# Up projections of a top-1 expert layer: full-precision matmuls replaced by three single-pass products, on eight cores of a Trainium2

## The chip, the cores and the metric

The kernel runs on 8 cores of one Trainium2 chip. Each core has one of the 8 sequences (512 tokens of 128 features) and all the weights; the cores exchange nothing. The metric is the device time in microseconds of the slowest core, as the median of the runs shown. A profiled execution is one run more, with its own time.

Engines: PE is TensorE (PEld its weight loads), DVE is VectorE, ACT is ScalarE, POOL is GpSimd, SP is SyncE. Each works off its own queue in order, and they wait for each other through semaphores.

## The reference, cut to what matters

Two layers. The first multiplies a state-space branch with a gate; the gate holds attention with 16 heads and an expert layer with 8 experts in 4 groups, of which one expert per token counts. The change lies in the up projections of these 8 experts.

```python
# first layer
xn = layernorm(x)
s = ssm(xn)                              # in_proj, conv of 4 taps, gate, scan, out_proj
y = xn + mha(xn)                         # 16 heads of 8
x1 = layernorm(y) * ln1_g + ln1_b
gp = softmax(x1 @ w_group); ep = softmax(x1 @ w_expert)     # top group, top expert in it
h = relu(einsum('td,edf->etf', x1, w1) + b1)                # 8 experts, 128 -> 256
moe = einsum('te,etd->td', combine, einsum('etf,efd->etd', h, w2) + b2)
x = x + s * silu(layernorm(x1 + moe))
# second layer
xn = layernorm(x)
s = linear_attention(xn)
g = top-3 of 15 geglu experts (xn) + a shared geglu expert (xn)
return x + s * silu(g)
```

## The kernel before

The order of work is written out by hand. Every engine runs the same loop over steps `s` from 0 to `END`, and tables say what each step holds. Tokens come in two halves `h` of 256 (`SH`). The first 64 steps make the attention's maxima (PE L441, DVE L935); 16 steps behind them run the scores (PE L459), the exponentials (ACT L754) and, in steps of their own, the weighted sums (PE L471). GpSimd has no loop: its work stands in a hand-written list, in which `shift_pieces(n)`, `heads(n)`, `shifted(n)` (L1293 to L1317) serve item `n` of the attention, eight steps each.

`post_at` is the way from a half's attention output to its expert layer. Its steps start at `POST0[h]` and are ordered by `POST_AT`: projection, residual, `rstd1` (GpSimd, L1270 and L1272), `z` (DVE L922), its transposition `turn2` (PE L418), `x1` (ACT L787, which writes `x1T`), `logits`, `group` to `comb` (a chain of some fourteen small DVE instructions, L993 to L1020, with two exponentials on ACT, L790 and L793, between them).

`MOE0[h]` lists the steps at which the eight up projections of half `h` run (`expert_up`, PE L548); the down projection of an expert (`expert_down`, PE L561) follows 3 steps (`DOWN0`) later, and the weighted sum (`add_expert`, DVE L1041) with it. ACT puts bias and relu between up and down (`expert`, L804). For the second half `x1` is step 92, `logits` 93, `group` 94, `gexp` 95, `expert` 96, `eexp` 97, and the first up is step 97, the second 99, the first down 100.

`SPLIT1` are nine steps, 78 to 94, at which the up weights of the second layer's experts are split already into rounded parts (ACT L894) and rests (DVE L1248). The second layer's `unit_up` (PE L658 to L660) multiplies with these: high by high, high by low, low by high, each a single pass of type `float32r`. `unit_down` is L673, in full precision.

After the second half's `z`, GpSimd runs `residual(1)` (L1375 and L1377) and then waits for the statistics of the first half's sum (`rsqrt(2, ...)`, L1270). The scalings of the second layer's down weights by `mult` (`scale_down`, L1322, and L1370 for the shared expert) stand in its list behind `shifted(3)`, `shifted(4)` and `shifted(5)`; the first `unit_up` waits for all three (`scaled1`).

Of the kernel before, what the change touches and what calls it, by code (L numbers as in the profile page):

```python
# [12 lines left out]
F32 = mybir.dt.float32  # L13
# [43 lines left out]
TAP = 3  # L57
SECOND = 4
# [88 lines left out]
def build(nc, d, out):  # L147
    with ExitStack() as ctx:
# [3 lines left out]
        def sem(name):  # L152
            return ctx.enter_context(nc.semaphore(name))

        def flat(ap):
            return ap.rearrange("p a n -> p (a n)")
# [10 lines left out]
        w1 = sb("w1", [P, E0, F0])  # L167
# [7 lines left out]
        sfc2 = sb("sfc2", [P, 2, P])  # L175
        ident = sb("ident", [P, P])
# [42 lines left out]
        x1T = sb("x1T", [P, H, SH])  # L219
        gl = sb("gl", [P, TH, G0 + E0])  # L220
# [22 lines left out]
        bias1 = sb("bias1", [P, T, P])  # L243
        lqT = sb("lqT", [P, S])
        lk = sb("lk", [P, T, P])
# [4 lines left out]
        l_on = sb("l_on", [P, T, P])  # L250
        l_oT = sb("l_oT", [P, S])
        s1 = sb("s1", [P, T, P])
# [31 lines left out]
        xnb_made = sem("xnb_made")  # L284
        qm_made, qx_made = sem("qm_made"), sem("qx_made")
# [36 lines left out]

        def tiles(ap):
            return ap.rearrange("p (t n) -> p t n", n=P)
# [89 lines left out]
        def _(pe):  # L414
# [118 lines left out]
            def expert_up(h, e):  # L533

                k = h * E0 + e
                if e == 0:
                    pe.wait_ge(gb.read, gb.full(f"turn2_{h}"))
                if k == 0:
                    pe.wait_ge(w_moe0, 16 * 2)
                    pe.wait_ge(ga.read, ga.full("s_turn"))  # L540
                if k == EARLY:
                    pe.wait_ge(exp_done, ITEMS * NI)
                if 1 <= k < EARLY:
                    pe.wait_ge(z_sb, 2 * k)
                if k >= EARLY + 2:
                    pe.wait_ge(z_sb, 2 * (k - 1))
                for c in range(2):
                    mm = pe.matmul(ps_z(k)[:, SH * c:SH * (c + 1)], w1[:, e, c * P:(c + 1) * P], x1T[:, h, :], start=True, stop=True)  # L548
                mm.then_inc(z_made, 1)
# [186 lines left out]
        def _(act):  # L736
# [43 lines left out]
            def post_at(h, p):  # L780
# [4 lines left out]
                if p == POST_AT["x1"]:  # L785
                    act.wait_ge(gb.made, gb.full(f"turn2_{h}"))
                    a.activation(x1T[:, h, :], ps_b[:, 0:SH], ACT.Identity, bias=col("ln1_b"), scale=col("ln1_g")).then_inc(gb.read, 1)  # L787
                if p == POST_AT["gexp"]:
                    act.wait_ge(c.sem, c.after("gsub"))
                    a.activation(g4[:, 1], g4[:, 0], ACT.Exp).then_inc(c.sem, 1)  # L790
# [78 lines left out]
            for s in range(END):  # L869
# [14 lines left out]
                for h in range(H):  # L884
                    post_at(h, post_step(h, s))
                if s == SPLIT1[0]:
                    act.wait_ge(ga.read, ga.full("k3"))
                    act.wait_ge(gb.read, gb.full("q3"))
                    act.wait_ge(w_ffn1, 16 * 4)
                    a.copy(stack_a[:, 0, :], sfc1[:]).then_inc(fc1_hi, 1)  # L890
# [17 lines left out]
        def _(dve):  # L908
# [60 lines left out]
            def post_at(h, p):  # L969
# [15 lines left out]
                if p == POST_AT["z"]:  # L985
# [3 lines left out]
                    normal(z1, r1, 1, TH * h, TH).then_inc(c.sem, 1)  # L989
                if p == POST_AT["group"]:  # L990
# [273 lines left out]
        def _(pool):  # L1264
# [54 lines left out]

            def scale_down(lo, hi):  # L1320
# [40 lines left out]
            pool.wait_ge(w_ffn1, 16 * 4)  # L1361
            scale_down(0, E1 // 2)
# [3 lines left out]
            scale_down(E1 // 2, E1)  # L1366
# [3 lines left out]
            p.tensor_tensor(sfc2[:], sfc2[:], wide("s_mult", 2).unsqueeze(2).broadcast_to([P, 2, P]), ALU.mult).then_inc(scaled1, 1)  # L1370
# [10 lines left out]
            shifted(6)  # L1381
            residual(0)
# [3 lines left out]
            residual(1)  # L1386
            pool.wait_ge(consts.sem, consts.after("m8v"))
# [104 lines left out]
```

## Time and profile before

| | us |
|---|---|
| median of 3 runs | 199.72 (198.68 to 200.1) |
| the profiled execution | 199.35 |
| its span (slowest core) | 197.6 |
| spans of the eight cores | 193.7 to 197.6 |
| PE busy | 167.9 (85%) |
| DVE busy | 138.4 (70%) |
| ACT busy | 97.1 (49%) |
| POOL busy | 66.2 (33%) |

The rows below are of the slowest core, and their times count from its first instruction. A busy PE is not a PE at its peak, since matmuls overlap. "L12" is line 12 of the kernel. A group counts a full-precision matmul as two records, with a weight load each. The bracket behind an instruction is the idle time before it and who ended that.

### The profile page before, as it was taken

The numbers are of one execution on the slowest core, as the hardware profiler recorded it, in microseconds if no ns is written. First come the engines' busy times: TensorE is split into PE (matmuls) and PEld (weight loads), VectorE is DVE, ScalarE is ACT, GpSimd is POOL, SyncE is SP. The second block draws the span as 40 slices with busy tenths as digits, with TensorE's granted clock in tenths as the row PEclk, the third lists the DMA queues.
The fourth block names the chain that finished last, engine by engine and source line by source line (L and its number), as shares of the span: only waits on it lengthen the run. The fifth ranks groups of instructions, "written<-read, shape, count | busy, mean of one in ns | idle before, by whom it ended". The sixth has DMA issues, their size and how long they took to land.

```text
span 197.6 us, 3400 instructions; the slowest of 8 cores (193.7 to 197.6 us)
## 1 busy us (share of the span) xinstructions
PE 167.9 (85%) x1100; PEld 119.7 (61%) x1100; DVE 138.4 (70%) x398; ACT 97.1 (49%) x203; POOL 66.2 (33%) x85
## 2 busy tenths in 40 slices
PE   0179798798989898998899789799977999999981
PEld 0034233354545444555476678689967999899970
DVE  1613669968668668885613487884789879997884
ACT  2025345676555645666787674454742342334420
POOL 1610046999967676263400033110011280000000
PEclk9999958999999999999999999999999999999996
DMA  6999970000000000000000000000000000000000
GB/s 118 287 301 302 336 263 2 0 0 5 3 0 3 0 0 0 3 0 0 0 3 2 0 3 2 0 0 0 3 0 2 3 0 0 3 27 2 5 0 27
DMA packets 4175, 8.42 MB, mean 43 GB/s; under 512 B 807, under 2 KB 3006, under 8 KB 3774
## 3 DMA queue, kind: packets, MB, share of 16 engines
q1 hardware_dynamic: 3726, 7.62, 12.5%
q10 hardware_dynamic: 432, 0.59, 1.4%
q8 instruction: 9, 0.15, 0.3%
q14 instruction: 8, 0.07, 0.1%
HBM read 7.94 MB, written 0.26 MB: 42 GB/s over the span
## 4 chain that ended last, share of the span: by engine, by line
PE 68%; DVE 12%; issue 6%; POOL 5%; ACT 4%; DMA 2%; SPq 0%; DVEq 0%; POOLq 0%; ACTq 0%
PE bank L459 8%; PE bank L471 8%; PE bank L673 6%; PE bank L561 6%; PE bank L548 6%; PE bank L441 6%; PE bank L424 5%; PE bank L418 4%; PE bank L660 3%; PE bank L658 3%; PE bank L659 3%; DMA x_all<-in_x 2%; POOL uc L1331 2%; DVE acc L1187 2%; DVE nm L935 1%
## 5 line engine op out<-in xcount | busy, mean ns | idle before, releaser
L935 DVE TENSOR_REDUCE nm<-bank 128x1 f32<-128x512 f32 x64 | 42.7, 685 | 17.8 <-PE bank L441 17.8
L754 ACT ACTIVATE probs<-bank 128x512 f32<-128x512 f32 x64 | 37.1, 599 | 26.8 <-PE bank L459 26.5
L459 PE MATMUL bank<-qx,ks 128*128 128x512 f32 x64 | 32.4, 511 | 1.2 <-ACT probs L754 0.8
L845 ACT ACTIVATE gel<-bank,vec 128x256 f32<-128x256 f32 x34 | 16.0, 474 | 27.9 <-PE bank L660 27.1
L441 PE MATMUL bank<-ks,qm 128*128 128x512 f32 x56 | 24.5, 440 | 1.4 <-DVE nm L935 1.3
L1270 POOL TENSOR_SCALAR rstd<-mv 128x2 f32<-128x2 f32 x8 | 1.8, 225 | 55.7 <-DVE mv L917 55.7
L673 PE MATMUL bank<-fc,a 128*128 128x128 f32 x120 | 18.9, 280 | 1.6 <-DVE acc L1187 1.6
L1317 POOL TENSOR_TENSOR qx<-qs,vec 128x512 fp32r<-128x512 f32 x16 | 17.1, 1092 | 8.4 <-DVE qs L942 8.4
L459 PEld LDWEIGHTS bank<-qx,ks 128*128 128x128 f32 x64 | 12.0, 188 | 11.5 <-issue 9.7
L1169 DVE SCALAR_TENSOR_TENSOR a<-bank,vec,gel 128x256 f32<-128x256 f32 x34 | 16.3, 480 | 3.7 <-PE bank L660 1.6
L1187 DVE SCALAR_TENSOR_TENSOR acc<-bank,comb,acc 128x128 f32<-128x128 f32 x60 | 18.0, 342 | 0.3 <-PE bank L673 0.2
L561 PE MATMUL bank<-w,hz 128*128 128x128 f32 x128 | 17.2, 277 | 1.2 <-ACT hz L804 1.2
L1293 POOL TENSOR_TENSOR qm<-qs,vec 128x1024 fp32r<-128x1024 f32 x7 | 13.3, 1897 | 14.4 <-DVE qs L929 14.4
L561 PEld LDWEIGHTS bank<-w,hz 128*128 128x128 f32 x128 | 16.3, 191 | 2.5 <-ACT hz L804 2.0
L804 ACT ACTIVATE hz<-bank,vec 128x256 f32<-128x256 f32 x32 | 13.3, 470 | 8.5 <-PE bank L548 5.2
L673 PEld LDWEIGHTS bank<-fc,a 128*128 128x128 f32 x120 | 15.8, 190 | 2.7 <-issue 1.7
L471 PE MATMUL bank<-probs,v_aug 128*32 128x256 f32 x256 | 17.1, 385 | 0.0
L548 PE MATMUL bank<-x1T,w 128*128 128x256 f32 x64 | 16.5, 383 | 0.0
L441 PEld LDWEIGHTS bank<-ks,qm 128*128 128x128 f32 x56 | 10.9, 194 | 9.0 <-DVE nm L935 5.0
L1041 DVE SCALAR_TENSOR_TENSOR acc<-bank,comb,acc 128x128 f32<-128x128 f32 x32 | 9.7, 343 | 8.7 <-PE bank L561 8.4
L548 PEld LDWEIGHTS bank<-x1T,w 128*128 128x128 f32 x64 | 11.2, 190 | 1.2
L747 ACT ACTIVATE stack_a<-bank,vec 128x512 fp32r<-128x512 f32 x8 | 6.2, 776 | 11.4 <-PE bank L424 11.4
(206 smaller groups left out, 322.4 us busy)
## 6 DMA issues: line engine op xcount, KB each, us to landing
w<-in_w SPq DMA_DIRECT2D x2, 1024.0 KB, 10.7
fc<-in_fc SPq DMA_DIRECT2D x1, 1920.0 KB, 16.4
fc<-in_fc SPq DMA_DIRECT2D x1, 960.0 KB, 18.1
rows<-in_rows SPq DMA_DIRECT2D x1, 512.0 KB
x_all<-in_x SPq DMA_DIRECT2D x2, 128.0 KB, 3.9
w_k<-in_w_k ACTq DMA_DIRECT2D x1, 256.0 KB, 4.8
w_q<-in_w_q ACTq DMA_DIRECT2D x1, 256.0 KB, 6.2
w_dt<-in_w_dt SPq DMA_DIRECT2D x1, 256.0 KB, 5.1
```

The costliest lines, as they stand in the source:

```text
L441: pe.matmul(ps_m[i % 2][:], q, k, start=True, stop=True).then_inc(s_made, 1)
L459: pe.matmul(ps_t[j % 2][:], ks[:, g, kt * P:(kt + 1) * P], qx[:, n % 2, 2 * rp:2 * rp + 2, :], start=True, stop=True).then_inc(t_made, 1)
L471: mm = pe.matmul(ps_o[32 * r:32 * r + 32, 0:SH], v_aug[:, kt, 4 * g + r, :], probs[:, 2 * kt + r // 2, r % 2 * SH:(r % 2 + 1) * SH], start ...
L548: mm = pe.matmul(ps_z(k)[:, SH * c:SH * (c + 1)], w1[:, e, c * P:(c + 1) * P], x1T[:, h, :], start=True, stop=True)
L561: mm = pe.matmul(ps_y[k % 2][:, t * P:(t + 1) * P], hz[:, k % 2, c, t * P:(t + 1) * P], w2[:, e, c, :], start=(c == 0), stop=(c == 1))
L673: mm = pe.matmul(ps_y[k % 2][:, t * P:(t + 1) * P], a1[:, k % RING, t * P:(t + 1) * P], w, start=True, stop=True)
L754: a.activation(probs[:, j % ITEMS, :], ps_t[j % 2][:], ACT.Exp, scale=SCALE).then_inc(exp_done, 1)
L845: a.activation(gel[:, k % RING, :], ps_g[k % RING][:, 0:SH], ACT.Gelu, bias=bias).then_inc(gelu_done, 1)
L935: v.tensor_reduce(nm[:, n % 2, t, r:r + 1], ps_m[i % 2][:], AX, ALU.max, negate=True).then_inc(s_read, 1)
L1169: v.scalar_tensor_tensor(out=a1[:, k % RING, :], in0=ps_g[k % RING][:, SH:S], scalar=bias, in1=gel[:, k % RING, :], op0=ALU.add, op1=ALU.m ...
L1187: ins = v.scalar_tensor_tensor(out=sums, in0=ps_y[k % 2][:, t * P:(t + 1) * P], scalar=1.0 if u < 2 else comb1[:, TH * h + t, u - 2:u - 1] ...
L1317: p.tensor_tensor(qx[:, n % 2, 2 * rp:2 * rp + 2, :], q, one.unsqueeze(2).broadcast_to([P, 2, SH]), ALU.mult).then_inc(qx_made, 1)
```

## The change

The eight up projections of the first layer's experts are computed as `unit_up` does: `w1` and `x1T` are each split into a rounded part and a rest, and three single-pass matmuls (high by high, high by low, low by high) replace each full-precision one. The parts are made as follows.

- Weights: at steps 30, 37, 45 and 53 ACT rounds two experts (512 columns) into `w1_hi`; GpSimd subtracts (`split_up`) behind `shifted(3)` to `shifted(6)`. `w1_lo` lies in the memory of `w1`.
- Activations: after `x1T`, ACT copies it to `x1T_hi`, and one step later DVE subtracts to get `x1T_lo`. The half's first up waits for it (`x1_parts`).
- The three scalings of the second layer's down weights move from their places in GpSimd's list to behind `residual(1)`.
- To make room in SBUF, six buffers of the second layer (`bias1`, `lqT`, `lk`, `l_on`, `l_oT`, `s1`) are laid over `up`, `tap`, `uc` and `th`. No DMA is added, moved or changed.

```diff
@@ -55,6 +55,7 @@
 AT = {"k1": 0, "q1": 1, "bo": 3, "k2": 5, "q2": 7, "k3": 11, "q3": 15, "conv": 7, "tables": 22, "z0": 29, "z1": 36, "p": 44,
       "res": 52, "s_turn": 58}
 TAP = 3
+W1_AT = [30, 37, 45, 53]
 SECOND = 4
 SHIFT, OUTPUT = 10, LAG + 10
 WEIGHTED = [LAG + 5, LAG + 5, LAG + 9, LAG + 9]
@@ -152,6 +153,9 @@
         def sem(name):
             return ctx.enter_context(nc.semaphore(name))
 
+        def tiles(ap):
+            return ap.rearrange("p (t n) -> p t n", n=P)
+
         def flat(ap):
             return ap.rearrange("p a n -> p (a n)")
 
@@ -164,7 +168,7 @@
         w_out0 = sb("w_out0", [P, 2, P])
         w_o0 = sb("w_o0", [P, P])
         w_gate0 = sb("w_gate0", [P, G0 + E0])
-        w1 = sb("w1", [P, E0, F0])
+        w1_hi = sb("w1_hi", [P, E0, F0], F32R)
         w2 = sb("w2", [P, E0, 2, P])
         w_qkv1 = sb("w_qkv1", [P, 3 * P])
         w_proj1 = sb("w_proj1", [P, P])
@@ -173,6 +177,9 @@
         fc2 = sb("fc2", [P, E1, P])
         sfc1 = sb("sfc1", [P, 2 * FS])
         sfc2 = sb("sfc2", [P, 2, P])
+        with nc.sbuf_tensor("w1", [P, E0, F0], F32) as w1:
+            pass
+        w1_lo = sb("w1_lo", [P, E0, F0], F32R)
         ident = sb("ident", [P, P])
         block1 = sb("block1", [P, P])
         vec = sb("vec", [P, NVEC])
@@ -217,6 +224,8 @@
         r1 = sb("r1", [P, TH, P])
         z1 = sb("z1", [P, TH, P])
         x1T = sb("x1T", [P, H, SH])
+        x1T_hi = sb("x1T_hi", [P, H, SH], F32R)
+        x1T_lo = sb("x1T_lo", [P, H, SH], F32R)
         gl = sb("gl", [P, TH, G0 + E0])
         gm = sb("gm", [P, 3, TH])
         g4 = sb("g4", [P, 8, TH, G0])
@@ -240,16 +249,16 @@
         gel = sb("gel", [P, RING, SH])
         a1 = sb("a1", [P, RING, SH])
         acc1 = sb("acc1", [P, T, P])
-        bias1 = sb("bias1", [P, T, P])
-        lqT = sb("lqT", [P, S])
-        lk = sb("lk", [P, T, P])
+        bias1 = tiles(up[:, 0, 0:S])
+        lqT = tap[:, 1, :]
+        lk = tiles(uc[:, 0, :])
         lv = sb("lv", [P, T, P + 4])
         kvx = sb("kvx", [P, P + H1])
         lden = sb("lden", [P, TH, H1])
         lrd = sb("lrd", [P, TH, H1])
-        l_on = sb("l_on", [P, T, P])
-        l_oT = sb("l_oT", [P, S])
-        s1 = sb("s1", [P, T, P])
+        l_on = tiles(uc[:, 1, :])
+        l_oT = th[:, 0, :]
+        s1 = tiles(th[:, 1, :])
         fth, fv = r1, z1
         fw = sb("fw", [P, TH, P])
 
@@ -282,6 +291,7 @@
         ssm_gu = sem("ssm_gu")
         stack_hi = sem("stack_hi")
         xnb_made = sem("xnb_made")
+        w1_round, w1_split, x1_parts = sem("w1_round"), sem("w1_split"), sem("x1_parts")
         qm_made, qx_made = sem("qm_made"), sem("qx_made")
         s_made, s_read = sem("s_made"), sem("s_read")
         pieces = sem("pieces")
@@ -319,9 +329,6 @@
         def strips(ap):
 
             return ap.rearrange("p t (r c) -> p t r c", r=4)
-
-        def tiles(ap):
-            return ap.rearrange("p (t n) -> p t n", n=P)
 
         def moe0_at(s):
 
@@ -544,8 +551,15 @@
                     pe.wait_ge(z_sb, 2 * k)
                 if k >= EARLY + 2:
                     pe.wait_ge(z_sb, 2 * (k - 1))
+                pe.wait_ge(w1_split, e // 2 + 1)
+                if e == 0:
+                    pe.wait_ge(x1_parts, 2 * h + 2)
                 for c in range(2):
-                    mm = pe.matmul(ps_z(k)[:, SH * c:SH * (c + 1)], w1[:, e, c * P:(c + 1) * P], x1T[:, h, :], start=True, stop=True)
+                    o = ps_z(k)[:, SH * c:SH * (c + 1)]
+                    hi, lo = w1_hi[:, e, c * P:(c + 1) * P], w1_lo[:, e, c * P:(c + 1) * P]
+                    pe.matmul(o, hi, x1T_hi[:, h, :], start=True, stop=False)
+                    pe.matmul(o, hi, x1T_lo[:, h, :], start=False, stop=False)
+                    mm = pe.matmul(o, lo, x1T_hi[:, h, :], start=False, stop=True)
                 mm.then_inc(z_made, 1)
 
             def expert_down(h, e):
@@ -785,6 +799,8 @@
                 if p == POST_AT["x1"]:
                     act.wait_ge(gb.made, gb.full(f"turn2_{h}"))
                     a.activation(x1T[:, h, :], ps_b[:, 0:SH], ACT.Identity, bias=col("ln1_b"), scale=col("ln1_g")).then_inc(gb.read, 1)
+                    act.wait_ge(gb.read, gb.full(f"turn2_{h}"))
+                    a.copy(x1T_hi[:, h, :], x1T[:, h, :]).then_inc(x1_parts, 1)
                 if p == POST_AT["gexp"]:
                     act.wait_ge(c.sem, c.after("gsub"))
                     a.activation(g4[:, 1], g4[:, 0], ACT.Exp).then_inc(c.sem, 1)
@@ -883,6 +899,10 @@
                         a.copy(oT[:], ps_o[:, 0:SH]).then_inc(ot_made, 1)
                 for h in range(H):
                     post_at(h, post_step(h, s))
+                if s in W1_AT:
+                    i = W1_AT.index(s)
+                    act.wait_ge(w_moe0, 16 * 2)
+                    a.copy(w1_hi[:, 2 * i:2 * i + 2, :], w1[:, 2 * i:2 * i + 2, :]).then_inc(w1_round, 1)
                 if s == SPLIT1[0]:
                     act.wait_ge(ga.read, ga.full("k3"))
                     act.wait_ge(gb.read, gb.full("q3"))
@@ -987,6 +1007,9 @@
                     if h:
                         dve.wait_ge(acc0_init, 1)
                     normal(z1, r1, 1, TH * h, TH).then_inc(c.sem, 1)
+                if p == POST_AT["x1"] + 1:
+                    dve.wait_ge(x1_parts, 2 * h + 1)
+                    v.tensor_tensor(x1T_lo[:, h, :], x1T[:, h, :], x1T_hi[:, h, :].bitcast(F32), ALU.subtract).then_inc(x1_parts, 1)
                 if p == POST_AT["group"]:
                     dve.wait_ge(gb.made, gb.full(f"logits_{h}"))
                     n = G0 + E0
@@ -1317,6 +1340,12 @@
                     p.tensor_tensor(qx[:, n % 2, 2 * rp:2 * rp + 2, :], q, one.unsqueeze(2).broadcast_to([P, 2, SH]),
                                     ALU.mult).then_inc(qx_made, 1)
 
+            def split_up(i):
+
+                pool.wait_ge(w1_round, i + 1)
+                w = w1[:, 2 * i:2 * i + 2, :]
+                p.tensor_tensor(w1_lo[:, 2 * i:2 * i + 2, :], w, w1_hi[:, 2 * i:2 * i + 2, :].bitcast(F32), ALU.subtract).then_inc(w1_split, 1)
+
             def scale_down(lo, hi):
 
                 p.tensor_tensor(fc2[:, lo:hi], fc2[:, lo:hi], vec[:, V["mult"] + lo:V["mult"] + hi].unsqueeze(2).broadcast_to([P, hi - lo, P]),
@@ -1358,16 +1387,15 @@
             shift_pieces(3)
             heads(5)
             shifted(3)
-            pool.wait_ge(w_ffn1, 16 * 4)
-            scale_down(0, E1 // 2)
+            split_up(0)
             shift_pieces(4)
             heads(6)
             shifted(4)
-            scale_down(E1 // 2, E1)
+            split_up(1)
             shift_pieces(5)
             heads(7)
             shifted(5)
-            p.tensor_tensor(sfc2[:], sfc2[:], wide("s_mult", 2).unsqueeze(2).broadcast_to([P, 2, P]), ALU.mult).then_inc(scaled1, 1)
+            split_up(2)
 
             def residual(h):
 
@@ -1379,11 +1407,16 @@
             shift_pieces(6)
             rsqrt(1, 0, TH, post[0], ["moments1", "eps1"])
             shifted(6)
+            split_up(3)
             residual(0)
             shift_pieces(7)
             shifted(7)
             rsqrt(1, TH, TH, post[1], ["moments1", "eps1"])
             residual(1)
+            pool.wait_ge(w_ffn1, 16 * 4)
+            scale_down(0, E1 // 2)
+            scale_down(E1 // 2, E1)
+            p.tensor_tensor(sfc2[:], sfc2[:], wide("s_mult", 2).unsqueeze(2).broadcast_to([P, 2, P]), ALU.mult).then_inc(scaled1, 1)
             pool.wait_ge(consts.sem, consts.after("m8v"))
             for h in range(H):
                 rsqrt(2, TH * h, TH, tail[h], ["moments2", "eps2"])
```

## Rows read from the trace of the kernel before

**Rows 1.** The page, chain that ended last, by engine

```profile
PE 68%; DVE 12%; issue 6%; POOL 5%; ACT 4%; DMA 2%; SPq 0%; DVEq 0%; POOLq 0%; ACTq 0%
```

**Rows 2.** Windows of 10 us: busy us per engine, granted PE clock, DMA share, GB/s

```profile
120.00:130.00 10.00, 8.84 (x61) 7.60 (x59) 8.54 (x36) 5.37 (x16) 1.74 (x4) 1.00 0.00 0
```

**Rows 3.** Chain in order of time: start us, length us, what

```profile
97.67 0.86 PE bank L548 x4
...
126.75 0.87 PE bank L548 x4
...
128.51 0.86 PE bank L548 x4
...
137.80 0.87 PE bank L548 x4
...
180.26 0.44 PE bank L673 x4
181.41 0.44 PE bank L673 x4
```

**Rows 4.** Timeline around the second half's first up, several engines: start us, length us

```profile
120.16 0.73 POOL L1377 TENSOR_TENSOR acc<-acc,rows 128x256 f32<-128x256 f32 x1
...
120.53 0.91 DVE L1248 TENSOR_TENSOR qx<-fc,ks 128x512 fp32r<-128x512 f32 x1 [1.04 <-ACT ks L894]
...
122.27 0.17 DVE L998 TENSOR_TENSOR g<-gl,gm 128x8 f32<-128x8 f32 x1
122.32 1.89 PE L548 MATMUL bank<-x1T,w 128*128 128x256 f32 x8
...
124.39 0.21 ACT L793 ACTIVATE g<-g 128x8 f32<-128x8 f32 x1 [1.71 <-DVE g L1010]
...
125.20 0.22 POOL L1270 TENSOR_SCALAR rstd<-mv 128x2 f32<-128x2 f32 x1 [4.31 <-DVE mv L917]
...
125.38 1.16 PE L561 MATMUL bank<-w,hz 128*128 128x128 f32 x8 [1.16 <-ACT hz L804]
```

**Rows 5.** Groups by line and form: busy us, mean ns, idle before

```profile
L1331 POOL TENSOR_TENSOR uc<-uc,tap 128x512 f32<-128x512 f32 x6 | 7.7, 1278 | 2.0 <-ACT tap L774 1.7 <-POOL uc L1331 0.3
...
L894 ACT CAST qs<-fc 128x512 fp32r<-128x512 f32 x4 | 2.4, 628 | 0.0
...
L1322 POOL TENSOR_TENSOR fc<-fc,vec 128x1024 f32<-128x1024 f32 x1 | 1.9, 1892 | 0.0
...
L1322 POOL TENSOR_TENSOR fc<-fc,vec 128x896 f32<-128x896 f32 x1 | 1.7, 1679 | 0.0
...
L1062 DVE TENSOR_TENSOR zt<-tht,zg 128x256 f32<-128x256 f32 x2 | 0.9, 426 | 0.1
...
L818 ACT CAST xT_hi<-bank 128x256 fp32r<-128x256 f32 x2 | 0.8, 388 | 0.0
...
L1370 POOL TENSOR_TENSOR sfc<-sfc,vec 128x256 f32<-128x256 f32 x1 | 0.6, 613 | 0.0
```

**Rows 6.** Timeline of ACT alone, exponentials at steps 30 to 54

```profile
52.67 1.09 ACT L754 ACTIVATE probs<-bank 128x512 f32<-128x512 f32 x2 [1.89 <-PE bank L459]
...
62.27 1.09 ACT L754 ACTIVATE probs<-bank 128x512 f32<-128x512 f32 x2 [1.06 <-PE bank L459]
...
81.15 0.60 ACT L754 ACTIVATE probs<-bank 128x512 f32<-128x512 f32 x1 [1.24 <-PE bank L459]
```

**Rows 7.** Timeline of POOL and of DVE around the first half's z

```profile
86.39 2.04 POOL L1317 TENSOR_TENSOR qx<-qs,vec 128x512 fp32r<-128x512 f32 x2 [0.79 <-DVE qs L942]
...
88.36 0.59 DVE L922 TENSOR_SCALAR z<-r,mv,rstd 128x128 f32<-128x128 f32 x2
```

**Rows 8.** Timeline of POOL and of DVE around the first half's L998

```profile
93.81 2.04 POOL L1317 TENSOR_TENSOR qx<-qs,vec 128x512 fp32r<-128x512 f32 x2 [2.36 <-DVE qs L942]
94.05 0.82 DVE L998 TENSOR_TENSOR g<-gl,gm 128x8 f32<-128x8 f32 x1
```

**Rows 9.** Windows of 1 us where the granted clock falls, columns as in 2

```profile
22.00:23.00 1.00, 0.75 (x4) 0.32 (x4) 0.64 (x2) 0.72 (x1) 0.00 (x0) 1.00 1.10 369
...
24.00:25.00 1.00, 0.64 (x1) 0.28 (x1) 1.00 (x3) 0.00 (x0) 0.00 (x0) 0.50 0.98 269
```

## The prediction

> **What bounds the kernel now.** I first read the chain of work that ended last, by engine [rows 1]: two thirds of the span is TensorE (PE). The reader should see from it that time taken out of PE's stream counts where PE is full, and that what matters elsewhere is who PE waits for. So next came busy time in stretches of 10 us, of which one stands here [rows 2]: from 120 to 130 us PE is busy 8.84 of 10, so something else holds PE up in it. Then the chain in order of time [rows 3], which shows the matmuls of L548 (`expert_up`, the ones that the change replaces) as a piece of 0.86 to 0.88 us per expert, thirteen of them on the chain between 97.67 and 137.80 us. Last, the timeline of the one place in the first expert layer where PE stops although its own work is at hand [rows 4].
>
> **What three single passes save.** Where PE is full, up and down alternate: the up of one expert starts 1.76 us before the next (126.75 to 128.51), of which 0.87 is the up [rows 3]. The second expert layer already uses the new form: one unit there is six such matmuls of 256 columns and a down projection. Its period is 181.41 - 180.26 = 1.15 us, of which the down takes 0.44, so six matmuls cost 0.71 us [rows 3]. The saving is 0.87 - 0.71 = 0.16 us per expert. Six ups of the first half lie on the path before the second half's projection is made, and six after PE has restarted at 125.38 [rows 4]; the others stand beside waits. 12 x 0.16 = 1.9 us, about 1 us before and 1 us after that place. The bound above is all 16 ups, 2.6 us; the one below is nothing for those before 110 us, where PE also serves the attention's last steps, 1.3 us.
>
> The row has 0.87 us for two full-precision matmuls of 256 columns. The Trainium skill (FP8 and Floating Point Precision, section TensorE Precision Notes) says full fp32 is four passes of the array; three of four would take 0.65 us and save 0.22 per expert, 2.6 us over twelve, where the unit's measured period gives 1.9. The unit's row decides, as it includes what six loads and six starts cost.
>
> **ScalarE's four rounding copies.** Each is 512 columns, as the casts at 0.63 us [rows 5]. At steps 37, 45 and 53 they follow exponentials behind which ScalarE idles; the rows at 62.27 and 81.15 show the first and the last of these three gaps, 1.06 and 1.24 us [rows 6]. These three cost nothing; without the gap each would cost up to 0.6. The one at step 30 falls between the two exponentials that begin at 52.67 without a gap [rows 6]. Queued behind it are three exponentials whose banks PE needs for the next scores. I take 0.3 us of PE time, between 0 and 0.6.
>
> **GpSimd during attention.** Four subtractions of 512 columns over two full tensors cost 1.28 us each (L1331 [rows 5]). Three stand where scalings of 1.68, 1.89 and 0.61 us stood [rows 5]; GpSimd idles over 1 us before each following need, so they cost nothing. The fourth, `split_up(3)`, is new between `shifted(6)`, which ends at 88.43, and `residual(0)`. VectorE starts `z` for the first half at 88.36 [rows 7]. Here the trace has a decisive trait: a VectorE instruction whose operands lie in SBUF stands still while GpSimd runs one. L998, on 8 columns, takes 0.82 us at 94.05 and ends as the first of two GpSimd multiplications ends, where the same line takes 0.17 us at 122.27 with GpSimd idle [rows 8, 4]. L1248 at 120.53 takes 0.91 instead of 0.68 us, over the end of L1377 [rows 4]. So one of the two `z` normalizations can wait 1.1 us for `split_up(3)`; PE's transposition of `z` and the last maxima queue behind. PE and ScalarE have some slack there. I take 0.6, between 0 and 1.1. With the copy of step 30: 0.9 us.
>
> **The chain of x1T in the second half.** After `x1T` on ScalarE comes a copy of 256 columns, 0.39 us, ahead of the cast of fc1 in ScalarE's queue; then a VectorE subtraction of 256 columns, 0.43 us [rows 5], ahead of the whole gating chain in VectorE's queue. The gating chain is what PE waits for: L793 of ScalarE needs its result, behind L793 in ScalarE's queue come the relus L804 of the half's first expert, and PE stands 1.16 us for those until 125.38 [rows 4]. Each delay here passes on whole: taken alone, these two cost 0.4 + 0.4 = 0.8 us.
>
> **The scalings moved behind `residual(1)`.** This is the largest term. GpSimd is idle from 120.89 (L1377) to 125.20, 4.31 us [rows 4], and the three scalings are 1.68 + 1.89 + 0.61 = 4.18 us [rows 5]. By occupancy alone they fit, at no cost. But they fill just the stretch in which VectorE runs the gating chain, with SBUF operands. I follow both queues in the time of the old trace:
>
> - 120.85: the first scaling starts. The cast of fc1, late by 0.4, lets L1248, which started at 120.53, start at 120.97; it waits until 122.5 and ends at 123.1.
> - The second scaling gets in at 123.1 and runs to 125.0. VectorE makes two sums of L1041 (an operand in PSUM) and then meets the new subtraction, which waits until 125.0 and ends at 125.3. Only then may PE begin the half's first up, at 122.32 before.
> - The third scaling runs from 125.3 to 125.9. `gl` and its maximum follow; L998 waits and ends at 125.95, against 122.44 before: 3.5 us late, the 0.8 above included.
> - Beyond it the queues are as before, so the relus and PE's restart are late by the same: 128.9 instead of 125.38 [rows 4].
>
> I take 3.5 us. If VectorE gets in ahead of the first scaling, the same sum gives 3.4. If GpSimd goes three times in a row, L1248 waits until 125.1 and the rest queues behind, 5 us. If no waiting exists the cost is 0.8, the end below.
>
> The Trainium skill (SBUF — State Buffer, section SBUF: two separate sides) says that VectorE and GpSimd take a shared pair of ports as a lock for a whole instruction, VectorE where it reads two SBUF inputs or runs in a two-port mode. By that rule the sum is the one above; by occupancy alone it would be 2.7 us less. The trace agrees: 0.82 against 0.17 us.
>
> **Sum.** -1.9 + 0.9 + 3.5 = +2.5 us. Against the profiled execution, 199.35 us (span 197.6 and 1.75 around it), that is 201.9; the median of the three runs is 0.37 above it, so 202.2 us. The new buffers lie over old ones that are read out by then; loads from HBM are not changed.
>
> **Rivals.**
> 1. *The clock of PE falls.* In my account PE stands from 122.7 to 125.3 and again from 126.8 to 128.9. Between 22 and 25 us PE was busy only 0.75 and 0.64 of the first and the third microsecond, and the granted clock went from 1.00 to 0.50, from 2.4 to 1.2 GHz [rows 9]. Against it: the stop of 1.16 us before 125.38 [rows 4] left it at 1.00 [rows 2]. Should it fall, and stay down for the first 4 us after the restart, these hold 2 us of work at full clock: another 2 us, 204.2.
> 2. *No lock, only the chain.* The long instructions of GpSimd let VectorE in. Then -1.9 + 0.3 + 0.8 = -0.8: 198.9 us, no measurable change. For it: the 4.31 us of idle time hold all 4.18. Against it: L998.
> 3. *Faster.* On the other side of my forecast: the copy and subtraction of `x1T` vanish into the waits for the cast and for PE that stand there now (VectorE idles 1.04 us before L1248 at 120.53), and the saving is that of up to 16 ups. Its place is VectorE's queue from 120.5 to 122.3; it decides if L998 starts no more than 0.3 us later than at its 122.27, counted from `z`. Then -1.9 to -2.6 with 0.3 for attention, near 197.5. Against it: the queue there is already back to back from 120.53.
>
> That the new matmuls do not gain at all I leave out as a case: the same form runs in the same kernel at 0.71 us per six.
>
> **Chances and range.** The forecast gets 0.38, rival 1 gets 0.22, rival 2 gets 0.25, rival 3 gets 0.15. The forecast's own bounds (saving 2.6 to 1.3, attention 0 to 1.7, lock 3.4 to 5) give +0.8 to +5.4, 200.5 to 205.1. The range goes from 198.4, which takes in rival 2 and leaves out rival 3, to 204.8, which takes in rival 1 and all but the last of the forecast's own. A change of about 1% (2.0 us) is what a measurement of this kernel can tell from none. Slower by more than that: rival 1 and 0.28 of the forecast's 0.38, 0.50. Within: rival 2 and the rest of the forecast, 0.35. Faster: rival 3, 0.15.
>
> **What the changed profile would show.** Up matmuls at 0.71 us per expert on the chain. The scaling instructions of GpSimd near 120 to 126 us, with L998's successor, the new subtraction or the fc1 subtraction stretched well over their 0.17 to 0.68 us; a stop of PE before the second half's first down of over 4 us in all, where 1.16 stood. `z` of the first half stretched to over 1 us beside `split_up(3)`. If those VectorE instructions keep their length beside the scalings, the lock step is wrong and the result is near 199. If a granted clock of 0.50 shows after 125 us, rival 1 holds.

## The result, and the profile after

The changed kernel takes 205.65 us (median of 4 runs, 204.2 to 205.85) against 199.82 in the same comparison, a ratio of 1.0267 with a 95% interval of 1.0227 to 1.0307: 5.3 us slower by the ratio (the two medians are 5.8 apart). The forecast was slower, at 202.2 within 198.4 to 204.8. The sign is right; the size lies outside the range. The profiled execution of after took 205.49 us, its span 203.7. Executions in which one die was disturbed and ran at a lower clock are left out of all medians and ratios; of e3b_passes_const that leaves two of four.

The page after, busy time per engine, granted clock in 40 slices, and the chain by engine. The cores reach the first half's `z` at different times (84.5 to 89.6 us in after, 84.3 to 88.4 before), so only stretches between two instructions are compared below.

```profile
PE 169.7 (83%) x1132; PEld 122.3 (60%) x1132; DVE 142.9 (70%) x400; ACT 100.0 (49%) x209; POOL 71.8 (35%) x89
...
PEclk9999958999999999999999999589999999999998
...
PE 66%; DVE 11%; issue 7%; ACT 6%; POOL 5%; DMA 3%; SPq 0%; ACTq 0%; POOLq 0%; DVEq 0%
```

Two slices in the middle have a fallen clock. The timeline of after around the second half's first up, slowest core, answers to [rows 4] (L1271 is the old L1248, L1021 the old L998, L1012 the new subtraction, L1351 and L1419 the scalings, L560 the new up, L575 the down):

```profile
119.89 0.60 DVE L942 TENSOR_SCALAR z<-r,mv,rstd 128x128 f32<-128x128 f32 x2
...
121.76 0.73 POOL L1405 TENSOR_TENSOR acc<-acc,rows 128x256 f32<-128x256 f32 x1
...
122.45 3.98 POOL L1351 TENSOR_TENSOR fc<-fc,vec 128x896 f32<-128x896 f32 x2
...
122.58 2.10 DVE L1271 TENSOR_TENSOR qx<-fc,ks 128x512 fp32r<-128x512 f32 x1 [1.49 <-ACT ks L914]
...
125.12 1.59 DVE L1012 TENSOR_TENSOR x1T_lo<-x1T,x1T_hi 128x256 fp32r<-128x256 f32 x1
126.39 0.79 POOL L1419 TENSOR_TENSOR sfc<-sfc,vec 128x256 f32<-128x256 f32 x1
...
126.86 0.36 PE L560 MATMUL bank<-x1T_hi,w_hi 128*128 128x256 f32 x1 [2.36 <-DVE gl L1016]
127.03 0.18 DVE L1021 TENSOR_TENSOR g<-gl,gm 128x8 f32<-128x8 f32 x1
...
130.16 2.07 PE L575 MATMUL bank<-w,hz 128*128 128x128 f32 x8 [0.91 <-ACT hz L820]
```

The queues do nearly what the prediction wrote down. L1271 waits for the first scaling (2.10 us for work of 0.68), the second scaling gets in after it, the new subtraction waits for that (1.59 for 0.42). The third wait that it named, of L998's successor behind the third scaling, is missing: L1021 takes 0.18 us. L1021 comes 7.14 us after `z` where L998 came 3.97 after it.

The windows of after behind PE's stop, columns as in [rows 2]:

```profile
126.00:128.00 2.00, 1.14 (x8) 1.17 (x9) 1.93 (x8) 0.21 (x1) 1.19 (x2) 0.87 0.00 0
128.00:130.00 2.00, 1.25 (x6) 0.95 (x5) 1.76 (x13) 0.83 (x4) 0.03 (x1) 0.50 0.00 0
130.00:132.00 2.00, 1.84 (x8) 1.79 (x9) 1.48 (x7) 0.83 (x3) 0.90 (x2) 0.50 0.00 0
132.00:134.00 2.00, 2.00 (x12) 1.89 (x10) 1.79 (x6) 0.44 (x2) 0.00 (x0) 0.50 0.00 0
134.00:136.00 2.00, 2.00 (x16) 1.86 (x16) 0.89 (x3) 1.23 (x4) 0.00 (x0) 0.92 0.00 0
```

After the stop PE works about 4 us at 1.2 GHz. The down that restarts it takes 2.07 us here and took 1.16 in [rows 4].

At the first half's `z`, the timeline of after shows `split_up(3)` (L1347) between its two instructions, which answers to [rows 7], 1.65 us for the 0.59 of before:

```profile
89.64 1.65 DVE L942 TENSOR_SCALAR z<-r,mv,rstd 128x128 f32<-128x128 f32 x2
89.67 1.27 POOL L1347 TENSOR_TENSOR w_lo<-w,w_hi 128x512 fp32r<-128x512 f32 x1
```

**Where the 5.3 us are.** Five stretches repeat to 0.1 us on all eight cores wherever the clock stays at 2.4 GHz, in every kernel of this study. Each is the difference of two start times read from the timelines: (a) first half's `z` to the last exponential, (b) on to the second half's `z`, (c) on to L998 or its successor, (d) on to PE's restart (the half's first down), (e) on to the weight load of the second layer's first down.

| kernel | a | b | c | d | e | clock falls in b to e |
|---|---|---|---|---|---|---|
| before | 18.81 | 11.13 | 3.97 | 3.11 | 19.38 | on no core |
| after | 19.33 | 10.93 | 7.15 | 3.12 | 18.92 | on all 8 |
| e3b_passes_const | 18.51 | 10.93 | 3.99 | 3.11 | 18.92 | no |
| e4_parts_unused | 19.64 | 11.13 | 7.13 | 3.12 | 19.38 | on all 8 |
| e1_scale_early | 21.01 | 10.93 | 4.55 | 3.11 | 18.93 | no |
| e2_scale_late_only | 18.82 | 11.13 | 3.98 | 4.84 | 19.38 | on 5 |
| e5_filler | 19.46 | 10.93 | 7.16 | 3.12 | 18.92 | no |
| e7_scale_gap | 18.51 | 10.93 | 4.55 | 3.11 | 18.92 | no |
| e8_later_splits | 18.51 | 10.94 | 4.00 | 2.83 | 19.48 | no |
| e12_later_subs | 18.52 | 10.93 | 4.00 | 3.35 | 18.92 | no |
| e10_small_pieces | 19.33 | 10.93 | 4.73 | 3.75 | 20.04 | on 4 |
| e13_memsets | 18.51 | 10.93 | 4.55 | 3.11 | 18.92 | no |
| e9_before_later_splits | 18.82 | 11.13 | 3.81 | 3.11 | 19.90 | no |

The values are those of cores whose clock holds in that stretch. Where it falls, after needs 12.36 to 12.38 in b (3 cores, +1.4) or 20.53 to 20.71 in e (4 cores, +1.6 to +1.8); on one core the fall is over before PE has work again and costs nothing.

### The profile page after: what moved, and what is told of

Read it like the earlier page. It is cut to its first block, busy times and chain, and to the rows that moved or that the text cites. A ratio compares the mean times of both kernels' runs of the same rounds, so it can differ in the third digit from the quotient of the medians.

```text
span 203.7 us, 3491 instructions; the slowest of 8 cores (196.8 to 203.7 us)
## 1 busy us (share of the span) xinstructions
PE 169.7 (83%) x1132; PEld 122.3 (60%) x1132; DVE 142.9 (70%) x400; ACT 100.0 (49%) x209; POOL 71.8 (35%) x89
## 4 chain that ended last, share of the span: by engine, by line
PE 66%; DVE 11%; issue 7%; ACT 6%; POOL 5%; DMA 3%; SPq 0%; ACTq 0%; POOLq 0%; DVEq 0%
PE bank L687 7%; PE bank L466 7%; PE bank L478 7%; PE bank L448 5%; PE bank L575 5%; PE bank L431 5%; PE bank L425 4%; PE bank L672 4%; PE bank L674 4%; PE bank L673 4%; DMA x_all<-in_x 3%; PE bank L560 2%; POOL uc L1360 2%; DVE nm L955 2%; PE bank L562 2%
## 5 line engine op out<-in xcount | busy, mean ns | idle before, releaser
L466 PE MATMUL bank<-qx,ks 128*128 128x512 f32 x64 | 31.8, 502 | 1.3 <-ACT probs L768 0.8
L575 PE MATMUL bank<-w,hz 128*128 128x128 f32 x128 | 18.4, 290 | 1.3 <-ACT hz L820 1.3
L575 PEld LDWEIGHTS bank<-w,hz 128*128 128x128 f32 x128 | 16.9, 204 | 2.2 <-ACT hz L820 2.1
L560 PE MATMUL bank<-x1T_hi,w_hi 128*128 128x256 f32 x32 | 10.6, 332 | 2.4 <-DVE gl L1016 2.4
L478 PEld LDWEIGHTS bank<-probs,v_aug 128*32 128x32 f32 x256 | 6.6, 109 | 7.7 <-issue 3.9
```

Source lines behind the costliest of these rows:

```text
L466: pe.matmul(ps_t[j % 2][:], ks[:, g, kt * P:(kt + 1) * P], qx[:, n % 2, 2 * rp:2 * rp + 2, :], start=True, stop=True).then_inc(t_made, 1)
L478: mm = pe.matmul(ps_o[32 * r:32 * r + 32, 0:SH], v_aug[:, kt, 4 * g + r, :], probs[:, 2 * kt + r // 2, r % 2 * SH:(r % 2 + 1) * SH], start ...
L560: pe.matmul(o, hi, x1T_hi[:, h, :], start=True, stop=False)
L575: mm = pe.matmul(ps_y[k % 2][:, t * P:(t + 1) * P], hz[:, k % 2, c, t * P:(t + 1) * P], w2[:, e, c, :], start=(c == 0), stop=(c == 1))
```

## The experiments

**e1_scale_early.** The scalings go where GpSimd has 20 us of idle time.

```diff
             shifted(7)
+            pool.wait_ge(w_ffn1, 16 * 4)
+            scale_down(0, E1 // 2)
+            scale_down(E1 // 2, E1)
+            p.tensor_tensor(sfc2[:], ...).then_inc(scaled1, 1)
             rsqrt(1, TH, TH, post[1], ["moments1", "eps1"])
             residual(1)
-            (the same four lines)
```

> The changed kernel with one thing moved: the three scalings of the second layer's down weights (4.18 us of GpSimd) stand behind shifted(7), where GpSimd idles over 20 us, and no longer behind residual(1). Theory A (GpSimd's scalings hold VectorE off its SBUF operands, and PE's stop lets its clock fall): from the second half's z to L998's successor 4.8 us instead of 7.1, no granted clock of 0.50 between 105 and 135 us, and 4 to 5 us less than the changed kernel's 205.65, so about 201. Theory B (the rounding copy and the subtraction of x1T, or the matmuls themselves, are what costs): the time stays within 1 us of 205.65.

Measured: 202.3 us (ratio 1.0123, 1.0105 to 1.0141), 2.9 below after by the two ratios. Stretch c is 4.55, and no clock falls. That is theory A, but 1.3 us short of 201. Stretch a says why, in the timeline of this kernel, POOL and VectorE at the first half's gating chain:

```profile
97.05 3.54 POOL L1351 TENSOR_TENSOR fc<-fc,vec 128x896 f32<-128x896 f32 x2
...
97.34 1.41 DVE L1030 TENSOR_TENSOR g<-g,gm 128x8 f32<-128x8 f32 x1
98.78 1.82 DVE L1032 TENSOR_TENSOR g<-gl 128x8 f32<-128x8 f32 x1
```

The same scalings now hold the first half's chain: two instructions on 8 columns take 1.41 and 1.82 us, one scaling each, and a grows by 1.7. I had moved the collision instead of removing it.

**e2_scale_late_only.** The kernel before with only the scalings moved.

```diff
-            pool.wait_ge(w_ffn1, 16 * 4)
-            scale_down(0, E1 // 2)        # behind shifted(3)
-            scale_down(E1 // 2, E1)       # behind shifted(4)
-            p.tensor_tensor(sfc2[:], ...) # behind shifted(5)
             residual(1)
+            (the same four lines)
```

> The kernel before with only the three scalings moved behind residual(1). Theory A: z to L998 grows from 3.97 us by about 2.4 (two scalings in the way of L1248 and L998, without the new subtraction in between), so the time is 2 to 2.5 us above the kernel before, 202.2, and up to 1.5 more where the clock of PE falls. Theory B: no change, 199.8, as the scalings fit into idle time of GpSimd.

Measured: 202.92 us (1.0172, 1.0109 to 1.0235), 3.4 slower by the ratio, with no matmul changed. Its timeline:

```profile
119.37 4.24 POOL L1322 TENSOR_TENSOR fc<-fc,vec 128x896 f32<-128x896 f32 x2
...
120.80 0.73 DVE L998 TENSOR_TENSOR g<-gl,gm 128x8 f32<-128x8 f32 x1
...
122.48 1.16 DVE L1003 SCALAR_TENSOR_TENSOR g<-g,rows 128x8 f32<-128x8 f32 x1
...
125.63 2.08 PE L561 MATMUL bank<-w,hz 128*128 128x128 f32 x8 [2.89 <-ACT hz L804]
```

The lock alone costs 1.73 us, in d (L998 starts as before and waits inside its 0.73), not 2.4 in c: here L1248 starts ahead of the first scaling, so one wait less arises. The clock falls on five of eight cores and adds 1.4 to 3.0 us there, which is the rest. Theory B is out.

**e4_parts_unused.** All the preparation, but full-precision matmuls.

```diff
-                    hi, lo = w1_hi[:, e, c * P:(c + 1) * P], w1_lo[:, e, c * P:(c + 1) * P]
-                    pe.matmul(o, hi, x1T_hi[:, h, :], start=True, stop=False)
-                    pe.matmul(o, hi, x1T_lo[:, h, :], start=False, stop=False)
-                    mm = pe.matmul(o, lo, x1T_hi[:, h, :], start=False, stop=True)
+                    mm = pe.matmul(o, w1_hi[:, e, c * P:(c + 1) * P].bitcast(F32), x1T[:, h, :], start=True, stop=True)
```

> The changed kernel with all its preparation and its waits, but with full-precision matmuls of w1_hi and x1T in the up projections, so these have rounded weights. It measures what the preparation costs alone. Theory A: 205.65 plus the saving given back, 0.7 to 1.9: 206.4 to 207.5. Theory B, that the new matmuls are what slows it: below 205, near 200.

Measured: 205.16 us (1.0254, 1.0186 to 1.0323), which cannot be told from after. Stretch c is 7.13 and the clock falls on all cores: what slows the change is its preparation. The time is below the 206.4 to 207.5 expected of theory A; the fallen clock costs 0.3 to 0.4 us on three cores, 1.4 on two and 1.7 on three. Against after, a is 0.31 longer, b 0.20, e 0.46, a saving of 0.97 us by the passes.

**e3b_passes_const.** The passes without the preparation: they multiply two constant tiles, so the output is not the reference's. A first form, e3_passes_only, with `w1` and `x1T` read unsplit, gave no result.

```diff
-                    mm = pe.matmul(..., w1[:, e, c * P:(c + 1) * P], x1T[:, h, :], start=True, stop=True)
+                    pe.matmul(o, w_one[:], x_one[:], start=True, stop=False)
+                    pe.matmul(o, w_one[:], x_one[:], start=False, stop=False)
+                    mm = pe.matmul(o, w_one[:], x_one[:], start=False, stop=True)
```

> The kernel before with three single-pass matmuls of constant tiles for each full-precision one in the up projections, so their values are not the reference's, and no part is made except two small constant tiles during attention. It measures the saving of the passes alone. By the unit's row: 1.9 us, 197.9. By the differences that the first runs show between full and single passes at equal preparation (0.31 us before the attention's end, 0.20 from there to the second half's z, 0.45 from PE's restart to the second layer): 1.0 us, 198.8, because the tail chain on VectorE and ScalarE takes over as the bound behind PE's restart.

Measured: 198.4 and 198.92 us (two runs), beside a median of 199.7 for the kernel before. Stretches a, b and e are 0.30, 0.20 and 0.46 shorter than before, 0.96 us in all. This confirms the smaller of the two savings expected, 1.0 us; the estimate by the unit's row, 1.9, is twice what was measured.

**e5_filler.** Matmuls that nobody reads keep PE busy in its three stops: 8 before the last transposition of the attention's output, 18 before the second half's first up, 6 before its first down. The middle one:

```diff
                 if e == 0:
+                    if h:
+                        for _ in range(18):
+                            pe.matmul(ps_z(k)[:, 0:SH], w1_hi[:, 0, 0:P], x1T_hi[:, 0, :], start=True, stop=True)
                     pe.wait_ge(x1_parts, 2 * h + 2)
```

> The changed kernel with matmuls that nobody reads put into PE's three stops in the first expert layer: 8 before the last transposition of the attention's output, 18 before the second half's first up, 6 before its first down (0.12 us each). They change no other engine. Theory: the falling clock costs 1.4 to 1.8 us on every core on top of the lock. Then no granted clock of 0.50 shows between 100 and 190 us, the stretch from z to L998's successor stays at 7.15 us, from restart to the second layer's first down it is 18.9 on all cores, and the time is about 204.2. Rival: the clock's fall only happens while PE waits, and the time stays at 205.6.

Measured: 203.13 us (1.0169, 1.0131 to 1.0206), 2.0 below after by the two ratios. Windows of this kernel, slowest core; after had a granted clock of 0.87 and then 0.50 between 126 and 134:

```profile
120.00:130.00 10.00, 8.10 (x64) 7.60 (x64) 8.20 (x25) 3.58 (x11) 6.58 (x6) 1.00 0.00 1
130.00:140.00 10.00, 9.62 (x78) 9.07 (x78) 7.59 (x28) 5.15 (x15) 1.82 (x4) 1.00 0.01 2
```

Stretch c stays at 7.16, e is 18.92 on all eight cores. So the lock and the clock are two costs: the waits are unchanged, the clock stays at 2.4 GHz, and the time falls by about the 1.4 to 1.8 us that the stretches of a core show (the intervals are 0.8 us wide to either side). The rival, that the clock only falls while PE waits anyway, is out.

**e7_scale_gap.** Scalings and `split_up(3)` behind the first half's gating.

```diff
             shifted(6)
-            split_up(3)
             residual(0)
             shift_pieces(7)
             shifted(7)
+            pool.wait_ge(post[0].sem, post[0].after("second"))
+            split_up(3)
+            (wait and the three scalings)
             rsqrt(1, TH, TH, post[1], ["moments1", "eps1"])
             residual(1)
-            (wait and the three scalings)
```

> The changed kernel with split_up(3) and the three scalings put behind shifted(7) and behind a wait for the first half's gating (its step second), so that GpSimd works from about 98.6 to 104 us, where VectorE has no chain that PE waits for. Theory A (lock): z0 to the last exponential falls from 19.33 (21.0 in e1_scale_early) to 18.5, as neither z nor the first gating chain is held; z to L998's successor is 4.55; no clock of 0.50 in between. With +0.5 for the copies in attention and -0.65 later: 199.9, the same as the kernel before. Rival (the preparation costs by its mere number of instructions): about 202, as e1_scale_early.

Measured: 199.49 us (0.9986, 0.9957 to 1.0014), no difference from the kernel before, as expected of theory A. The same instructions as in after, in another order, are 5.6 us faster by the two ratios. Stretch a falls from 19.33 to 18.51, by 0.82 of the 1.06 us that `z` had waited. What is left in c, 4.55 against 3.97, is the copy and the subtraction of `x1T`, 0.58 us.

Its timeline of PE also shows why e gives only 0.46 of the 0.96 us that six ups save:

```profile
128.85 0.37 PE L560 MATMUL bank<-x1T_hi,w_hi 128*128 128x256 f32 x1
...
130.04 0.71 PE L537 MATMUL bank<-b,cT 8*128 8x128 f32 x4 [0.23 <-ACT cT L812]
```

and its chain, which ran through nothing but PE here before ([rows 3], 126.75 and on), now has pieces of other engines in the same stretch:

```profile
126.23 0.72 POOL rstd L1295
127.05 0.61 DVE zt L942 x2
130.04 0.71 PE bank L537 x4
...
134.26 0.84 ACT hz L820 x2
136.24 0.59 PE bank L596 x4
137.35 0.89 PE bank L575 x8
138.96 0.89 PE bank L575 x8
```

PE reaches these places sooner and waits for them: the first half's tail on VectorE, and the relus and copies of ScalarE. That they take up the rest of the saving is read from this chain; no run separates them.

**e10_small_pieces.** The scalings stay behind `residual(1)`, in fifteen instructions.

```diff
-            scale_down(0, E1 // 2)
-            scale_down(E1 // 2, E1)
+            for e in range(E1):
+                scale_down(e, e + 1)
```

> The changed kernel, scalings where they are (behind residual(1)), but as fifteen instructions of 128 columns, one per expert, in place of two of 896 and 1024; the shared expert's stays. Same data, somewhat more GpSimd time in all. Theory A1 (a VectorE instruction waits for the one GpSimd instruction that runs, then has its turn): each wait shrinks to at most 0.3 us, so z to L998's successor is 4.6 to 5.4 us instead of 7.15, and the time 202 to 203. Theory A2 (both slow down together as long as GpSimd is busy, whatever the length of its instructions): it stays near 7.1 and 205.

Measured: c falls from 7.15 to 4.73 us, as theory A1 has it. The timeline:

```profile
122.71 6.29 POOL L1351 TENSOR_TENSOR fc<-fc,vec 128x128 f32<-128x128 f32 x15
122.84 0.81 DVE L1271 TENSOR_TENSOR qx<-fc,ks 128x512 fp32r<-128x512 f32 x1 [1.49 <-ACT ks L914]
...
124.09 0.46 DVE L1012 TENSOR_TENSOR x1T_lo<-x1T,x1T_hi 128x256 fp32r<-128x256 f32 x1
```

VectorE waits 0.13 us in L1271 and 0.04 in L1012, where it had waited 1.4 and 1.2, with GpSimd busy all the time. But the time is 204.2 us (1.0217, 1.0195 to 1.0239), not 202 to 203. The fifteen pieces take 6.29 us instead of the 3.6 of two, and so reach further: in d four instructions of the gating chain take 0.32, 0.38, 0.28 and 0.32 us instead of 0.17 each, and d grows by 0.63 us; GpSimd is then late for the first half's `rstd`, and e grows by 1.1 us. `z` still waits in a, and the clock falls on four cores. The wait's mechanism is shown; as a remedy it fails.

**e13_memsets.** Two long memsets at that place in e7_scale_gap.

```diff
             residual(1)
+            pool.wait_ge(pv_done, T * NI)
+            p.memset(v_aug[:], 0.0).then_inc(filler, 1)
+            pool.wait_ge(filler, 1)
+            p.memset(v_aug[:], 0.0).then_inc(filler, 1)
```

> e7_scale_gap with two memsets of 2048 columns (1.8 us each on GpSimd, on a buffer that attention has done with) behind residual(1), where the changed kernel has its scalings. They write SBUF and read none. The Trainium skill (SBUF — State Buffer, section SBUF: two separate sides) says that a VectorE instruction with two SBUF inputs is held only by a GpSimd instruction that reads SBUF. By it z to L998's successor stays at 4.55 us and the time at 199.5. If any GpSimd work holds VectorE there, 6.5 to 7 us, and 202 to 204 with the clock.

Measured: 200.09 us (1.0024, 0.999 to 1.0059), c still 4.55. From two timelines of this kernel:

```profile
121.82 1.81 POOL L1423 MEMSET v_aug<- 128x2048 f32 x1
...
121.96 0.69 DVE L1272 TENSOR_TENSOR qx<-fc,ks 128x512 fp32r<-128x512 f32 x1 [1.49 <-ACT ks L915]
```

The subtraction runs at its full 0.69 us inside the memset. The Trainium skill (SBUF — State Buffer, section SBUF: two separate sides) states just this exception. By that rule the trace agrees: 0.69 beside a memset, 2.10 beside a scaling.

**e8_later_splits and e12_later_subs.** e7_scale_gap with two fc1 splits taken out of the second half's chain, once with their casts, once without.

```diff
-W1_AT = [30, 37, 45, 53]
+W1_AT = [29, 37, 45, 53]
-SPLIT1 = [ATT_END - 8 + 2 * i for i in range(1 + (E1 + 1) // 2)]
+SPLIT1 = [ATT_END - 8 + 2 * i for i in range(7)] + [ATT_END + 15, ATT_END + 18]   # e8: casts and subtractions
+SUB1 = SPLIT1[:7] + [ATT_END + 15, ATT_END + 18]                                   # e12: VectorE alone, SPLIT1 unchanged
```

> e7_scale_gap with the last two splits of fc1 (a cast on ScalarE and a subtraction on VectorE each) moved from steps 92 and 94 to 101 and 104, so that they no longer stand in the second half's chain, and the first rounding copy at step 29 instead of 30. From z to L998's successor 3.4 us instead of 4.55, since 1.1 us of VectorE work leave the chain: about 198.7, better than both kernels if the splits fit beside the tail chain. If they are only shifted into the next wait, no gain over e7_scale_gap.

> e7_scale_gap with the first rounding copy at step 29 and with only VectorE's last two subtractions for fc1 moved to steps 101 and 104; ScalarE's casts stay at 92 and 94. In e8_later_splits the casts had moved too: 0.84 us less from z to PE's restart, 0.56 more behind it. If those 0.56 come from the casts in ScalarE's queue, this one has 18.9 behind the restart, about 4.2 from z to L998's successor, and a time of 198.8, 0.4 below e8_later_splits. If they come from VectorE's subtractions, it is no better than e8_later_splits, 199.2.

Measured: e8 199.18 us (0.9961, 0.9933 to 0.999), e12 198.92 us (0.9939, 0.9911 to 0.9966). Stretch c is 4.00 in both, not the 3.4 expected of e8. The timeline of e8 shows why: with the splits gone VectorE waits there for a down of PE, and adds its two sums before it comes to the subtraction of `x1T`.

```profile
121.12 0.61 DVE L1064 SCALAR_TENSOR_TENSOR acc<-bank,comb,acc 128x128 f32<-128x128 f32 x2 [1.53 <-PE bank L575]
...
121.65 0.42 DVE L1012 TENSOR_TENSOR x1T_lo<-x1T,x1T_hi 128x256 fp32r<-128x256 f32 x1
```

In e8 the casts in ScalarE's queue cost 0.56 us in e; with the casts left where they were that is gone (18.92), for 0.5 more in d. So c, d and e together are 26.31 and 26.27 us, and the 0.4 us expected between e8 and e12 does not show beyond their intervals. e12 has the lowest median of the kernels that compute the reference's values, 1.2 us below the one before by the ratio.

**e9_before_later_splits.** The control: `SPLIT1` of e8 in the kernel before, nothing else.

> The kernel before with the last two splits of fc1 moved to steps 101 and 104, as in e8_later_splits. A control: if the splits alone are worth what e8_later_splits gains, the single passes bring nothing by themselves. I expect z to the restart 0.8 us shorter, 0.6 longer behind it, so 199.6, and e8_later_splits 0.3 to 0.5 below it by the saving of the passes (0.96) less the copy and the subtraction of x1T.

Measured: 199.93 us (0.9999, 0.9967 to 1.0031). Moving the splits brings nothing without the passes (c -0.16 and d 0 where 0.8 less was expected, e +0.52), so the gain of e8, 0.8 us by the ratio, needs the new matmuls. For e12, which moves the subtractions alone, no such control was run.

## Why the prediction was right in sign and too small

Two steps failed. The saving was put at 1.9 us and is 0.96; the fall of PE's clock was put at nothing in the forecast's sum and costs 1.4 to 1.8 us.

**The lock step held.** It said that L998's successor comes 3.5 us late, with waits of L1248 and of the new subtraction, each behind one scaling, and a last short one of L998 itself. The profile after has the first two waits and 3.18 us. PE's stop of over 4 us in all came out as 2.36 and 0.91. e2 (the move alone), e7 (another place) and e10 (short pieces) show the cause. Of the 3.18, the copy and the subtraction of `x1T` are 0.58 (predicted 0.8), the lock 2.60 (predicted 2.7).

**Attention: predicted 0.9, measured 1.16.** `z` behind `split_up(3)` costs 0.82 (a in after against e7), where I took 0.6. The copy at step 30 costs 0.34: from the first matmul of the maxima to the first `z` the cores with the shorter early clock fall need 68.56 us on average before and 68.90 after, and 68.52 in e8, where the copy stands at step 29. I took 0.3. The other three copies cost nothing that shows.

**The saving is the first term that failed.** The step was "12 x 0.16 = 1.9 us". The 0.16 per pair is there: in the chain of e7_scale_gap two downs start 138.96 - 137.35 = 1.61 us apart where two ups had 1.76 in [rows 3]. What failed is the twelve. e3b measures 0.96 us, which is 0.08 for each of them. PE was full in those stretches, but by the chain of e7_scale_gap ScalarE's relus, the copies to `cT` and `xT`, and the tail chain on VectorE stood close behind it and took over. The bound below that I gave, 1.3, was too high as well: it counted the six ups behind the restart in full, 0.96, and they gave 0.46. The prediction also read all thirteen pieces of L548 on the chain as 0.86 to 0.88 us; two, at 109.11 and 130.01, are 1.07 and 1.06, and no term rests on that.

**The clock is the second, and it decides.** "Rival 1" had 0.22 and 204.2 us; my forecast, without it, had 0.38. It is what happened: the clock fell on every core, and cost time on seven. Its price, 2 us, was about right (1.4 to 1.8 on a core); its weight was not. I held the stop of 1.16 us that left the clock alone against it, though my own account had stops of 2.6 and 2.1 us with little work between, and [rows 9] shows it falling where PE was still busy 0.75 and 0.64 of a microsecond.

Together: -0.96 + 1.16 + 3.18 + about 1.6 = +5.0, against 5.3 measured (4.5 to 6.1). With the terms measured and the clock at full speed it would have been +3.4, still short. Rival 1 was not right in its number either: 204.2 counts the 1.9 us of saving, and with 0.96 it would have been 205.1. That the memory laid over old buffers costs nothing agrees with d, which is 3.11 or 3.12 before and after.

The Trainium skill (FP8 and Floating Point Precision, section TensorE Precision Notes) counts four passes for full fp32, from which I had estimated 0.65 us for an up of three. Measured is 1.61 - 0.89 = 0.72 us, so the unit's row, 0.71, was the right price and the estimate from the page too low; both missed what the next engine leaves of it.

## What to carry to other kernels

Idle time of GpSimd is no free place for an instruction that reads SBUF: look at what VectorE does meanwhile, and keep long GpSimd instructions away from chains of small VectorE instructions that TensorE waits for. If an added wait makes TensorE stand longer, price the fallen clock as part of it; here it was 1.4 to 1.8 us on seven of eight cores. And before a saving per matmul is multiplied, look how far the next engine is behind TensorE in that stretch; replacing the operands by constants (e3b) measures it in one run.

## What the runs showed of the hardware that I had not expected

The clock also fell earlier, on three cores of after at 108.5 to 111.3 us and on three each of e4 and e10, at the wait for the last `oT`, although b outside of it is no longer in after than in e3b, where it fell on none. What sets this apart is open.

A memset does not hold a VectorE subtraction with two SBUF inputs (e13). It did hold a normalization with one SBUF input and per-partition scalars, in the timeline of the kernel before: two instructions that elsewhere take 0.6 us take 2.39, to the end of the memset:

```profile
7.99 0.29 POOL L1279 COPY bv_wide<-vec 128x128 f32<-128x128 f32 x1
8.07 2.39 DVE L922 TENSOR_SCALAR xn<-x_all,mv,rstd 128x128 f32<-128x128 f32 x2 [0.66 <-POOL rstd L1272]
...
8.51 1.80 POOL L1282 MEMSET v_aug<- 128x2048 f32 x1
```

A copy and two short memsets run into the long one without a gap, and VectorE does not get in between, as it did between the pieces of e10. So it is not only what GpSimd does that decides; the two rows differ in the kind of VectorE instruction, and no run isolates it. This wait stands in the measured times: in the kernel before it falls on cores 1, 5 and 6, which come to attention's first maximum at 19.1 to 19.5 us, the other five at 16.0 to 17.4, and the slowest core is one of the three. In after it falls on cores 1, 3 and 4, and the slowest core is again among them.

Fifteen multiplications of 128 columns take 6.29 us on GpSimd beside VectorE's chain, two of together 1920 columns 3.57 ([rows 5]).
